# A gated cross-attention kernel: the per-batch-row code becomes a hardware loop, the key loads are cut into more transfers, and one ScalarE step moves by one tile

## The chip, the cores and the metric

The kernel runs on one core of a Trainium2 chip. The core has five engines that run their own instruction streams and meet only at semaphores: TensorE (PE, matrix products; PEld is its weight load), VectorE (DVE), ScalarE (ACT), GpSimd (POOL) and SyncE (SP), which here issues nearly all transfers; 16 DMA engines carry them out. The metric is the time of one execution on the device in microseconds (us), lower is better.

## The reference

One block on `x` (16 batch rows, 256 positions, 128 features): a cross attention to a context of 1601 keys, then a stack of six local-attention and feed-forward layers. Each result is added back through a tanh gate.

```python
def _L0_xattn_ref(q, k, v, mask, ...):          # 16 heads of 8 features
    qh = _split_heads(q @ w_q + b_q)            # (16, 16, 256, 8)
    kh = _split_heads(k @ w_k + b_k)            # (16, 16, 1601, 8)
    vh = _split_heads(v @ w_v + b_v)
    scores = einsum('bhqd,bhkd->bhqk', qh, kh) / sqrt(8)
    scores = where(mask, -1e9, scores)
    attn = softmax(scores, axis=-1)
    out = einsum('bhqk,bhkd->bhqd', attn, vh)
    return out @ w_o + b_o                      # after merging the heads

x = x + tanh(g_xattn) * _L0_xattn_ref(_layernorm(x), ctx, ctx, mask, ...)
x = x + tanh(g_ffn) * _L0_ffn_ref(_layernorm(x), ...)   # DEPTH = 6 layers
```

The change touches only the cross attention.

## The kernel before

The program has two phases. `cross_phase` computes the cross attention for 16 batch rows, some 117 us a row. `ffn_phase` then runs the six layers. The second phase is not changed, but it already has a hardware loop over the layers, made by the same helper `hinted_loop` (line 83).

**Numbers as three bfloat16 parts.** Scores need float32 accuracy. So keys and queries are each split into a high, a middle and a low bfloat16 part (`kp`, `qp`). The parts are written to DRAM (`k_scr`, `q_scr`) and read back in another layout: in `k_op[q]` (one tile for each quarter q of four heads) and `q_op` a column holds 72 numbers (3 x 3 parts x 8 features), so that one product over 72 partitions gives the score. `q_op` has two halves, used by batch rows in turn (`p`); `k_op` has only one copy of each quarter.

**Two passes.** For each head the kernel first computes scores with queries on the partitions (`b_s`, line 736) to find each query's maximum; VectorE reduces them (line 509). The negated maximum is split into three parts (`mp`, GpSimd, lines 357 to 366), and ScalarE's DMA queue writes them as three extra rows into `q_op` (line 480). In the second pass the scores are computed transposed, keys on the partitions (`b_e`, lines 750 and 754, mask first, then 75 rows with the maximum's parts), ScalarE takes the exponential (`eT`, line 436), and a product with the values accumulates in `b_pv` (line 656).

**The order of work.** A batch row has four quarters (q) of 13 key tiles (kt), so 52 steps (q, kt). `iteration(cur, nxt, prev, base)` writes out one pass over the 52 steps for each engine. It does the second pass of row `cur`, prepares row `nxt` (keys, queries, values, masks, then the first pass from step (2, 7) on, quarter 0 there, quarter 1 from (3, 7), quarters 2 and 3 from (0, 7) and (1, 7) of the next iteration), and finishes row `prev` (output product, norm). `rows` (line 224) calls `iteration` 18 times. The middle 14 calls come from an ordinary Python loop of seven turns with two rows each, so that all waits have constants as their values.

**What sits around step (0, 9).** On ScalarE, after the exponentials of the step: the first split of the keys at (0, 7) (line 451, needed by GpSimd), the three DMA issues of `mp` at kt 9 of every quarter (line 480, which wait for GpSimd's `mp_ready`), and the second split of the keys at (0, 10) (line 455). TensorE may compute the `b_e` bank of a step only when ScalarE has taken the exponential of the same bank one step earlier (`e_ready`, line 747 on).

**SyncE's order.** In an iteration: `xa`, `xb`, `x1_scr`, `xn_scr`; `k_scr`; key quarter 0 (`load_k`, line 261) once the second pass of `cur` has left quarter 0; `q_scr`; after quarter 1 is done `q_op` and key quarter 1; after quarter 2 key quarter 2; context and masks of the row after; after quarter 3 key quarter 3. Each key quarter is three transfers of 24 partitions; each `q_op` is nine transfers of 8 partitions.

Of the kernel before, what the change touches and what calls it, by code (L numbers as in the profile page):

```python
# [48 lines left out]
HX, DK = 16, 8  # L49
MROW = 9 * DK  # L50
KEYS = 1601
KT = -(-KEYS // P)
# [42 lines left out]
def cross_phase(nc, x1_scr, xn_scr, ident, identb, ins, NB):  # L95
# [6 lines left out]
    with ExitStack() as ctx:  # L102
# [66 lines left out]
        s = {n: sem(n) for n in (*per, *dma_per)}  # L169
        per.update(dma_per)  # L170
        kop_in = [sem(f"kop_in{i}") for i in range(4)]
        KOP = 3 * 16
        pool_passed = sem("pool_passed_x")
# [52 lines left out]
        def rows(eng, iteration):  # L226
# [6 lines left out]
            iteration(row(0, 0), row(1, 1), None, n0)  # L233
            for i in range(NB // 2 - 1):
                iteration(row(2 * i + 1, 1), row(2 * i + 2, 0), row(2 * i, 0), i * (2 * n2) + (n0 + n1))
                iteration(row(2 * i + 2, 0), row(2 * i + 3, 1), row(2 * i + 1, 1), i * (2 * n2) + (n0 + n1 + n2))
# [10 lines left out]
        def _(sp):  # L247
# [13 lines left out]
            def load_k(b, p, q):  # L261
                src = k_scr[p].rearrange("c (d h) k -> (c d) h k", d=DK)[:, 4 * q:4 * q + 4, :]
                for a in range(3):
                    sp.dma_start(k_op[q][24 * a:24 * a + 24, :, :], src).then_inc(kop_in[q], 16)

# [9 lines left out]
            def iteration(cur, nxt, prev, base):  # L275
# [18 lines left out]
                if nxt:  # L294
# [19 lines left out]
                    sp.wait_ge(start_in, 48)  # L314
                    sp.wait_ge(s["e_done"], count("e_done", b, 4 * KT, back=1))
                    for a in range(3):
                        for c in range(3):
                            r = 24 * a + 8 * c
                            sp.dma_start(q_op[r:r + DK, p, :, :], q_scr[p, a].rearrange("(d h) q -> d h q", d=DK)
                                         ).then_inc(s["qop_in"], 16)  # L320
                    load_k(b, p, 1)
                if nxt:
                    b, p = nxt
                    sp.wait_ge(start_in, 48)
                    sp.wait_ge(s["e_done"], count("e_done", b, 6 * KT, back=1))
                    load_k(b, p, 2)
                    sp.wait_ge(start_in, 48)
# [5 lines left out]
                    load_masks(b + 1)  # L333
                    sp.wait_ge(start_in, 48)
                    sp.wait_ge(s["e_done"], count("e_done", b, 8 * KT, back=1))
                    load_k(b, p, 3)

# [68 lines left out]
        def _(act):  # L406
# [17 lines left out]
            def iteration(cur, nxt, prev, base):  # L424
                where = uses(cur, nxt, prev)
                for q in range(4):
                    for kt in range(KT):
# [39 lines left out]
                        if prev and at == (1, 0):  # L467
                            rstd("y", prev, 1)
                        if kt == 9:

# [1199 lines left out]
```

## Time and profile before

| | |
|---|---|
| median of 3 runs | 5803.47 us (5796.96 to 5805.99) |
| profiled execution | 5805.99 us, its span 5804.2 us |
| instructions executed | 152686 |
| PE busy | 5510.9 us, 95% |
| ACT, DVE, POOL busy | 69%, 63%, 46% |
| granted PE clock, mean | 0.989 |
| cross attention | from the start to about 1990 us |
| six layers | the rest, about 619 us each |

The busy share of an engine is the sum of its instructions' times over the span. A matmul's end is modelled and matmuls overlap, so a PE that is busy need not be at its peak. In a timeline row, the number in brackets is the time that the engine was idle before the instruction, and what ended it. "issue" means that the profile shows nothing that the engine waited for. The granted clock is a share of full speed: 1.00 is 2.4 GHz, 0.50 is 1.2 GHz.

### The profile page before, as it was taken

The numbers are of one execution on the slowest core, as the hardware profiler recorded it, in microseconds if no ns is written. First come the engines' busy times: TensorE is split into PE (matmuls) and PEld (weight loads), VectorE is DVE, ScalarE is ACT, GpSimd is POOL, SyncE is SP. The second block draws the span as 40 slices with busy tenths as digits, with TensorE's granted clock in tenths as the row PEclk, the third lists the DMA queues.
The fourth block names the chain that finished last, engine by engine and source line by source line (L and its number), as shares of the span: only waits on it lengthen the run. The fifth ranks groups of instructions, "written<-read, shape, count | busy, mean of one in ns | idle before, by whom it ended". The sixth has DMA issues, their size and how long they took to land.

```text
span 5804.2 us, 152686 instructions
## 1 busy us (share of the span) xinstructions
PE 5510.9 (95%) x51848; PEld 3284.2 (57%) x51848; DVE 3647.2 (63%) x8009; ACT 4012.7 (69%) x10790; POOL 2655.6 (46%) x2284
## 2 busy tenths in 40 slices
PE   5999999999999789999999999999999999999997
PEld 2444444444444356666666666666666666666664
DVE  3666776677667456666666666666666666666664
ACT  2555555555555378787888788878887888878885
POOL 2211221122211166656566656656656665656563
PEclk9999999999999899999999999999999999999998
DMA  3232222222322133333333333333333333333332
GB/s 85 62 73 71 57 73 66 75 64 67 73 74 63 56 103 96 96 110 104 96 97 103 108 100 97 103 102 106 97 104 102 104 98 104 96 111 97 104 93 81
DMA packets 144890, 517.97 MB, mean 89 GB/s; under 512 B 29884, under 2 KB 46140, under 8 KB 125676
## 3 DMA queue, kind: packets, MB, share of 16 engines
q1 hardware_dynamic: 142572, 507.58, 30.9%
q8 instruction: 438, 7.18, 0.5%
q14 instruction: 344, 2.82, 0.2%
q10 hardware_dynamic: 1536, 0.40, 0.0%
HBM read 224.98 MB, written 30.68 MB: 44 GB/s over the span
## 4 chain that ended last, share of the span: by engine, by line
PE 44%; ACT 12%; issue 5%; DVE 2%; POOL 0%; DMA 0%; ACTq 0%; SPq 0%; DVEq 0%; POOLq 0%
PE b_qk L1442 9%; PE b_c L1483 6%; PE b_o L1401 5%; PE b_pt L1381 5%; ACT probs L1144 5%; PE b_sc L1369 4%; PE b_nv L1417 3%; PE b_qk L1453 3%; PE b_sc L1360 2%; ACT L1183 2%; ACT L79 2%; PE b_c L1513 2%; PE b_nv L1513 1%; ACT gg L1183 1%; ACT ln_n L1109 1%
## 5 line engine op out<-in xcount | busy, mean ns | idle before, releaser
L436 ACT ACTIVATE eT<-b_e 128x512 f32<-128x512 f32 (+1 forms) x1664 | 903.9, 594 | 875.6 <-PE b_e L754 755.0
L1144 ACT ACTIVATE probs<-b_sc,nb,rq 128x96 f32<-128x96 f32 (+1 forms) x3072 | 1324.7, 449 | 7.1 <-DVE nb L1277 5.9
L509 DVE CUSTOM_DVE_ANT_0 junk<-b_s,mq 128x1024 bf16<-128x1024 f32 (+1 forms) x1024 | 998.9, 990 | 373.5 <-PE b_s L736 359.4
L1068 POOL TENSOR_TENSOR probs<-probs,rsums 128x512 f32<-128x512 f32 (+1 forms) x768 | 717.8, 935 | 682.8 <-DVE rsums L1213 681.6
L1268 DVE TENSOR_REDUCE b_sc<-b_sc 128x4 f32<-128x512 f32 (+1 forms) x768 | 486.3, 633 | 820.1 <-PE b_sc L1369 819.8
L1131 ACT ACTIVATE probsT<-b_pt 128x512 f32<-128x512 f32 x768 | 456.2, 594 | 563.9 <-PE b_pt L1381 562.7
L1442 PE MATMUL b_qk<-xs,weights 128*128 128x256 f32 x3072 | 744.3, 385 | 55.1 <-ACT sq L1158 31.2
L750 PE MATMUL b_e<-mk,identb 128*128 128x512 bf16 (+1 forms) x1664 | 638.2, 384 | 21.0 <-ACT eT L436 20.1
L1144 ACT ACTIVATION_READ_ACCUMULATOR probs<-b_sc,nb,rq 128x1 f32 x3072 | 642.1, 209 | 0.0
L754 PE MATMUL b_e<-q_op,k_op 75*128 75x256 bf16 (+1 forms) x3328 | 641.5, 274 | 0.0
L1442 PEld LDWEIGHTS b_qk<-xs,weights 128*128 128x128 f32 x3072 | 557.4, 192 | 142.7 <-ACT sq L1158 43.7
L1401 PEld LDWEIGHTS b_o<-probsT,v 128*64 128x64 f32 x9216 | 373.0, 137 | 444.2 <-issue 306.9
L1247 DVE TENSOR_TENSOR rot_s<-b_qk,rot_tab 128x512 f32<-128x512 f32 x768 | 526.0, 685 | 120.8 <-PE b_qk L1442 115.0
L1037 POOL TENSOR_TENSOR kT<-kT,rot_p 128x1024 f32<-128x1024 f32 x192 | 454.8, 2369 | 303.8 <-DMA rot_p<-rot_s 291.7
L1401 PE MATMUL b_o<-probsT,v 128*64 128x64 f32 (+1 forms) x9216 | 517.8, 248 | 21.7 <-ACT probsT L1131 10.7
L736 PE MATMUL b_s<-k_op,q_op 72*128 72x512 bf16 (+1 forms) x2048 | 503.9, 342 | 27.7 <-DVE smax L509 13.7
L1158 ACT ACTIVATE sq<-b_qk 128x512 f32<-128x512 f32 x768 | 448.3, 598 | 118.4 <-DVE kT L1253 60.5
L656 PE MATMUL b_pv<-eT,vx 128*9 128x256 f32 x6656 | 519.8, 384 | 2.9 <-ACT eT L436 2.9
L1381 PE MATMUL b_pt<-ident,probs 128*128 128x128 f32 x3072 | 506.4, 288 | 0.5 <-POOL probs L1068 0.4
L1045 POOL TENSOR_TENSOR kT<-kT,rkb 128x1024 f32<-128x1024 f32 x192 | 452.5, 2357 | 107.5 <-DMA rkb<-rk_scr 107.4
L1037 POOL TENSOR_TENSOR qT<-qT,rot_p 128x1024 f32<-128x1024 f32 x192 | 453.6, 2363 | 88.1 <-DMA rot_p<-rot_s 66.3
L754 PEld LDWEIGHTS b_e<-q_op,k_op 75*128 75x128 bf16 (+1 forms) x3328 | 332.9, 100 | 253.6 <-issue 7.0
(133 smaller groups left out, 8363.1 us busy)
## 6 DMA issues: line engine op xcount, KB each, us to landing
rot_p<-rot_s SPq DMA_DIRECT2D x768, 256.0 KB, 2.4
rkb<-rk_scr SPq DMA_DIRECT2D x192, 512.0 KB, 6.4
k_op<-k_scr SPq DMA_DIRECT2D x192, 300.2 KB
v<-v SPq DMA_DIRECT2D x192, 256.0 KB, 3.5
k_scr<-kp SPq DMA_DIRECT2D x48, 400.2 KB, 3.5
weights<-in_ffn_w SPq DMA_DIRECT2D x27, 512.0 KB, 5.8
ctxT<-in_ctx SPq DMA_DIRECT2D x17, 800.5 KB, 8.5
q_op<-q_scr SPq DMA_DIRECT2D x144, 64.0 KB
```

The source lines that it names most:

```text
L436: nc.scalar.activation(eT[0:n, g % 2, i * 512:(i + 1) * 512], b_e[i][0:n, :], ACT.Exp).then_inc(s["e_ready"], 1)
L509: nc.vector.tensor_tensor_reduce(junk[:, half, 0:n], b_s[u % 2][:, 0:n], mq[:, p, qt, half * 1024:half * 1024 + n], 1.0, LOWEST, ALU.add, ...
L656: last = nc.tensor.matmul(b_pv[32 * h:32 * h + DK + 1, 0:S], vx[0:n, p, kt, 4 * q + h, :], eT[0:n, g % 2, h * S:(h + 1) * S], start=(kt == ...
L750: nc.tensor.matmul(b_e[i][0:n, :], identb[0:n, 0:n], mk[0:n, p, kt, :].unsqueeze(1).to_broadcast([n, 2, S]), start=True, stop=False, skip_ ...
L754: last = nc.tensor.matmul(b_e[i][0:n, j * S:(j + 1) * S], k_op[q][0:MROW + 3, 2 * i + j, kt * P:kt * P + n], q_op[0:MROW + 3, p, 4 * q + 2 ...
L1037: nc.gpsimd.tensor_tensor(dst, dst, rot_p[:, i % 2, :].rearrange("p (j t) -> p j t", j=4), ALU.add).then_inc(s["sum_ready"], 1)
L1068: nc.gpsimd.tensor_tensor(pu, pu, rsums[:, u % 2, :].unsqueeze(2).to_broadcast([P, 4, w]), ALU.mult).then_inc(s["pn_ready"], 1)
L1144: last = nc.scalar.activation(probs[:, t, k % 2, 2 * e + h, c0:P], b_sc[:, 512 * e + h * w:512 * e + (h + 1) * w], ACT.Exp, bias=nb[:, k % ...
L1247: nc.vector.tensor_tensor(per_block(rot_s[:, q % 2, 512 * (i % 2):512 * (i % 2 + 1)]), per_block(src), rot_tab[:, tab + 1, :].unsqueeze(1) ...
L1381: last = nc.tensor.transpose(b_pt[:, i * P:(i + 1) * P], probs[:, t, u % 2, i, :], ident[:, :])
L1401: last = nc.tensor.matmul(b_o[r, o0 + q0:o0 + q1], v[:, p, tile, vc], probsT[:, u % 2, c + q0:c + q1], start=True, stop=True, skip_group_c ...
L1442: last = nc.tensor.matmul(b_qk[:, 512 * (i % 2) + x * S:512 * (i % 2) + (x + 1) * S], weights[:, c0:c0 + P], xs[:, p, :], start=True, stop ...
```

## The change

Four edits, all in `cross_phase`:

1. The seven turns of two batch rows become a hardware loop on every engine. Wait values that depend on the row are then computed in registers, and the loop ends in a compare-and-branch that is taken six times.
2. A key quarter is loaded by nine transfers of 8 partitions instead of three of 24. The bytes are the same.
3. SyncE's order and waits: `q_op` no longer waits for quarter 1 of the current row but for the end of the row before it (`back=2`). Key quarter 2 goes behind the loads of context and masks. Key quarter 1 keeps its wait, now behind `q_op`.
4. ScalarE issues the three `mp` transfers at kt 10 instead of kt 9.

```diff
-        KOP = 3 * 16
+        KOP = 9 * 16
...
-            for i in range(NB // 2 - 1):
+            with hinted_loop(nc, eng, 0, NB // 2 - 1) as i:
                 iteration(row(2 * i + 1, 1), row(2 * i + 2, 0), row(2 * i, 0), i * (2 * n2) + (n0 + n1))
                 iteration(row(2 * i + 2, 0), row(2 * i + 3, 1), row(2 * i + 1, 1), i * (2 * n2) + (n0 + n1 + n2))
...
             def load_k(b, p, q):
-                src = k_scr[p].rearrange("c (d h) k -> (c d) h k", d=DK)[:, 4 * q:4 * q + 4, :]
                 for a in range(3):
-                    sp.dma_start(k_op[q][24 * a:24 * a + 24, :, :], src).then_inc(kop_in[q], 16)
+                    for c in range(3):
+                        r = 24 * a + 8 * c
+                        sp.dma_start(k_op[q][r:r + DK, :, :],
+                                     k_scr[p, c].rearrange("(d h) k -> d h k", d=DK)[:, 4 * q:4 * q + 4, :]
+                                     ).then_inc(kop_in[q], 16)
...
-                    sp.wait_ge(s["e_done"], count("e_done", b, 4 * KT, back=1))
+                    sp.wait_ge(s["e_done"], count("e_done", b, 8 * KT, back=2))
                     for a in range(3):
                         for c in range(3):
                             r = 24 * a + 8 * c
                             sp.dma_start(q_op[r:r + DK, p, :, :], q_scr[p, a].rearrange("(d h) q -> d h q", d=DK)
                                          ).then_inc(s["qop_in"], 16)
+                    sp.wait_ge(start_in, 48)
+                    sp.wait_ge(s["e_done"], count("e_done", b, 4 * KT, back=1))
                     load_k(b, p, 1)
                 if nxt:
                     b, p = nxt
-                    sp.wait_ge(start_in, 48)
-                    sp.wait_ge(s["e_done"], count("e_done", b, 6 * KT, back=1))
-                    load_k(b, p, 2)
+
                     sp.wait_ge(start_in, 48)
                     sp.wait_ge(s["vx_ready"], count("vx_ready", b, 4))
                     load_ctx(b + 1)
...
                     load_masks(b + 1)
-                    sp.wait_ge(start_in, 48)
-                    sp.wait_ge(s["e_done"], count("e_done", b, 8 * KT, back=1))
-                    load_k(b, p, 3)
+                if nxt:
+                    b, p = nxt
+                    for q in (2, 3):
+                        sp.wait_ge(start_in, 48)
+                        sp.wait_ge(s["e_done"], count("e_done", b, 2 * KT * (q + 1), back=1))
+                        load_k(b, p, q)
...
-                        if kt == 9:
+                        if kt == 10:
```

On ScalarE, steps (0, 7) to (0, 10) of a batch row before (`kp` the two key splits, `eT` the exponentials, `q_op<-mp` the transfers of the maximum's parts):

```order
L451 ACTIVATE kp<-kf 128x1601
L436 ACTIVATE eT<-b_e 128x512 x4
L480 DMA q_op<-mp 1x4x256 x3
L436 ACTIVATE eT<-b_e 128x512 x2
L455 ACTIVATE kp<-kf 128x1601
L436 ACTIVATE eT<-b_e 128x512 x2
```

The same place in the loop body now, from the last exponentials of step (0, 9) on:

```order
L442 ACTIVATE eT<-b_e 128x512
L439 REGISTER_ALU
L441 REGISTER_ALU
L442 ACTIVATE eT<-b_e 128x512
L439 REGISTER_ALU
L442 ACTIVATE eT<-b_e 128x512
L460 REGISTER_ALU
L461 ACTIVATE kp<-kf 128x1601
L482 ISA
L484 ISA
L486 DMA q_op<-mp 1x4x256 x3
L439 REGISTER_ALU
```

The three transfers stood between the exponentials of steps 9 and 10, ahead of the second key split; now they stand behind that split. Register instructions (REGISTER_ALU, and ISA where it computes a wait value) stand ahead of most waits.

On TensorE, the end of the loop body, where the code is now left by a branch (`b_s` is the first pass, `b_e` and `b_pv` the second):

```order
L755 REGISTER_ALU
L756 MATMUL b_e<-mk,identb 65x512
L760 MATMUL b_e<-q_op,k_op 65x256 x2
L662 MATMUL b_pv<-eT,vx 9x256 x4
L656 REGISTER_ALU
L662 MATMUL b_pv<-eT,vx 9x256 x4
L234 REGISTER_ALU
L234 COMPARE_AND_BRANCH
L742 MATMUL b_s<-k_op,q_op 128x512
```

The branch goes back to a `BRANCH_PREFETCH_HINT`, one register instruction and the first `b_s` products. The body of two batch rows has 370 register instructions on TensorE, 336 on ScalarE, 199 on VectorE.

## Rows read from the trace of the kernel before

**Rows 1.** Window of the steady cross attention: busy PE PEld DVE ACT POOL, clock, DMA.
```profile
140.00:1900.00 1760.00, 1734.63 (x13758) 780.63 (x13754) 1234.32 (x2433) 943.29 (x1726) 346.65 (x387) 1.00 0.28 68
```

**Rows 2.** Waits of PE, 140 to 1900 us: total us, times, longest.
```profile
PE b_e L750 <- ACT eT L436: 15.0, 17, 1.1
```

**Rows 3.** Timeline of ScalarE: start us, us, instruction, [idle before, what ended it].
```profile
123.95 1.82 ACTq L480 DMA_DIRECT2D q_op<-mp  x3
125.88 1.08 ACT L436 ACTIVATE eT<-b_e 128x512 f32<-128x512 f32 x2 [5.74 <-issue]
...
247.10 1.82 ACTq L480 DMA_DIRECT2D q_op<-mp  x3
249.03 1.08 ACT L436 ACTIVATE eT<-b_e 128x512 f32<-128x512 f32 x2 [3.85 <-issue]
250.00 1.54 ACT L455 ACTIVATE kp<-kf 128x1601 bf16<-128x1601 f32 x1
```

**Rows 4.** Timeline of GpSimd: the last instruction of the maximum's split.
```profile
246.68 0.39 POOL L366 CAST mp<-mres 4x256 bf16<-4x256 f32 x1 [0.17 <-POOL mres L363]
```

**Rows 5.** Timeline of TensorE, steps (0, 10) to (1, 0) of one row.
```profile
246.42 0.38 PE L754 MATMUL b_e<-q_op,k_op 75*128 75x256 bf16 x2
...
249.68 0.39 PE L750 MATMUL b_e<-mk,identb 128*128 128x512 bf16 x1 [1.01 <-ACT eT L436]
...
252.23 0.38 PE L750 MATMUL b_e<-mk,identb 65*65 65x512 bf16 x1
...
254.54 0.38 PE L750 MATMUL b_e<-mk,identb 128*128 128x512 bf16 x1
```

**Rows 6.** Timeline of TensorE: three longer idle times.
```profile
126.53 0.39 PE L750 MATMUL b_e<-mk,identb 128*128 128x512 bf16 x1 [3.43 <-ACT eT L436]
...
1948.40 0.39 PE L750 MATMUL b_e<-mk,identb 128*128 128x512 bf16 x1 [1.73 <-ACT eT L436]
...
3240.13 0.30 PE L1360 MATMUL b_sc<-lmask,identb 64*64 64x256 bf16 x4 [2.48 <-issue]
```

**Rows 7.** Windows behind those idle times: the clock is the third number from the end.
```profile
127.60:141.20 13.60, 13.60 (x62) 5.01 (x62) 4.41 (x9) 6.06 (x11) 5.89 (x2) 0.50 0.47 143
1950.40:1960.50 10.10, 10.10 (x55) 3.21 (x53) 0.42 (x1) 4.63 (x8) 0.00 (x0) 0.50 0.00 1
3240.60:3243.90 3.30, 3.30 (x21) 2.62 (x14) 2.46 (x6) 1.64 (x2) 0.66 (x1) 0.50 0.60 189
5100.00:5103.40 3.40, 3.12 (x29) 2.52 (x30) 3.07 (x7) 2.70 (x6) 0.14 (x1) 1.00 0.50 169
```

**Rows 8.** Line 892, the layer loop's branch: ns min/median/max, first and last start.
```profile
L892 PEldq COMPARE_BRANCH  x5: 88/3028/3259, 3236.4 to 5713.9; - x5
L892 ACTq COMPARE_BRANCH  x5: 44/49/76, 3236.7 to 5714.2; - x5
```

**Rows 9.** Windows, line 1483 alone: 400 us unrolled, 400 us in the loop.
```profile
2150.00:2550.00 400.00, 39.88 (x160) 28.75 (x160) 1.00 0.32 96
2760.00:3160.00 400.00, 40.21 (x162) 28.75 (x160) 1.00 0.33 98
```

**Rows 10.** Timeline of SyncE's queue: transfer issues.
```profile
43.70 1.14 SPq L264 DMA_DIRECT2D k_op<-k_scr  x3
...
51.92 2.98 SPq L319 DMA_DIRECT2D q_op<-q_scr  x9
...
283.50 3.01 SPq L319 DMA_DIRECT2D q_op<-q_scr  x9
```

**Rows 11.** Timeline of TensorE: the first products of the first pass.
```profile
62.63 1.50 PE L736 MATMUL b_s<-k_op,q_op 72*128 72x512 bf16 x4 [12.68 <-issue]
```

**Rows 12.** Windows: `k_op` quarter 0 with `q_scr` under way; `q_op` alone. DMA share before last.
```profile
273.80:279.60 5.80, 5.80 (x52) 2.88 (x51) 3.13 (x7) 3.12 (x6) 5.22 (x6) 1.00 0.75 163
284.90:286.90 2.00, 2.00 (x19) 0.83 (x17) 1.23 (x4) 1.12 (x3) 0.00 (x0) 1.00 0.48 66
```

**Rows 13.** Timeline of VectorE: the row maximum taken at step (2, 7).
```profile
298.16 0.17 DVE L588 TENSOR_TENSOR smax<-smax 128x8 f32<-128x8 f32 x1
```

## The prediction

> **What bounds the kernel now.** I read the busy table first, then windows over the cross attention, since the change touches that phase alone. In the steady stretch from 140 to 1900 us PE is busy for 1734.6 of 1760 us, with DVE at 70% and ACT at 54% [rows 1]. PE sets the pace, and the most that any edit there can win is the 25 us in which it is idle. The list of waits says what ends them: 15.0 us are waits of the `b_e` bank for ScalarE's exponential, 17 times, at most 1.1 us [rows 2]. No transfer is among PE's releasers there. So the reader asks of each edit: does it touch this one wait, or does it put something new on PE?
>
> The timelines show where the wait comes from. At step (0, 9) ScalarE issues the three `mp` transfers, but GpSimd finishes `mp` only at 246.68 + 0.39 = 247.07 us [rows 4]. So the issue starts at 247.10 and takes 1.82 us, and ScalarE has then been idle for 3.85 us before the exponential of step 10 at 249.03 [rows 3]. PE was free for the `b_e` products of step 11 at 248.67 and starts them at 249.68, 1.01 us late [rows 5]. This comes back once in each of the 14 rows of the steady stretch. In the row before them it is worse: ScalarE idle 5.74 us, PE idle 3.43 us [rows 3, 6]. Behind it the granted clock is at the lower level (1.2 GHz) for 13.6 us, with PE busy all the time [rows 7], which loses 6.8 us more.
>
> **Edit 4, kt 9 to 10.** ScalarE now takes the exponentials of step 10 and the key split (1.54 us, [rows 3]) before it asks for `mp`. The second `b_e` bank of step 10 is complete at 246.8 [rows 5], so the exponentials end by 247.4, the split by 248.9, and `mp` is ready by then: no waiting is left, only 1.82 us of issue, to 250.7. The exponential of step 11 ends at 250.7 + 0.6 + 0.1 = 251.4. PE, not held at step 11, wants the bank of step 12 at 252.23 - 1.01 = 251.2 [rows 5]. The stall shrinks from 1.0 to 0.2 us: 14 x 0.8 = 11 us won. In the first full row the same sum gives `mp` at 123.9, issue to 125.8, exponential to 126.5, and PE wanting it at 123.1 + 2.55 = 125.65: 0.85 us instead of 3.43. That wins 2.6 us, and as idle times of 1.0 us left the clock at 1.00 [rows 1], the 6.8 us as well: 9.4 us. The `mp` rows reach `q_op` 1.9 us later. PE needs them at (1, 0), now 254.54 - 0.8 = 253.7 [rows 5], and the last issue ends at 250.7, so 3.0 us are left for a 2 KB write. Bounds of this edit: nothing, if the stall only moves to step 12, and 14 x 1.0 + 3.4 + 6.8 = 24 us. I take 20.4.
>
> **Edit 1, the loop's branch.** The cross attention shows no such branch, but the layers have one from the same helper, also with a prefetch hint. ACT's takes 0.05 us, PE's a median of 3.03 us (its shortest, 0.088, is the exit) [rows 8]. PE then sits idle for 2.48 us, released by "issue" [rows 6]; the other three taken edges look the same. Here six edges are taken, each in a stretch where PE has no slack: 6 x 2.5 = 15 us.
>
> The clock adds to that. After three of the four edges of the layers it falls for some 3.3 us (0.50 in the third window, 1.00 in the fourth, the edge that was spared [rows 7]): 1.7 us lost, 1.3 on average. In the cross attention recovery took longer: an idle time of only 1.73 us was followed by 10.1 us at 0.50, and 3.43 us by 13.6 [rows 6, 7]. So the loss of an edge lies between 0 and 6.8 us. The two nearest rows are the layers' (same idle, other work) and the 1.73 us one (same work, nearly the idle time), 1.3 and 5.1; I take their mean, 3.3 with rounding. An edge then costs 5.8 us, six cost 35. The bounds are 6 x 2.5 = 15 and 6 x 9.3 = 56.
>
> The Trainium skill speaks against this edit too. Its page "Runtime: NRT & Kernel Launch", section "Instruction fetch mechanics", says that a taken branch to a target outside the buffered blocks stalls until that block is fetched, on whichever engine, and advises unrolling. By that rule all five engines would pay some 3 us at an edge; PE still sets the end, so the sum would be the same 35 us. The trace agrees for PE alone. The Trainium skill's page "Advanced Engine Details and Errata", section "Control Flow Timing", prices a compare-and-branch at about 108 ns; by that, as an estimate, six edges would come to 0.65 us, and the time would be that of the first rival below. The 3.03 us of [rows 8] contradict it for PE in this kernel.
>
> **Edit 1, the register values.** 370 register instructions per two batch rows on PE, 2590 in seven turns. The layers again give a measure: 400 us of the unrolled layer hold 160 products of line 1483, 400 us in the loop hold 162 [rows 9]. The looped code is not slower, so a register instruction is done there while earlier products still run. Here they stand closer: the 1760 us of [rows 1] hold 15 rows, 117 us each, so one register instruction comes per 2 x 117 / 370 = 0.63 us. In the layers it is one per 1.6 us (392 in the 16 rows of a layer, 16 of the 160 products belonging to a row, so 40 us each). Since the measured effect there is nothing or a gain, I take 0. The far bound has all of them exposed at 44 ns, the shortest sequencer step in the rows (ACT's branch, [rows 8]): 2590 x 0.044 = 114 us. That is a rival.
>
> **Edits 2 and 3, the transfers.** A transfer of 24 partitions keeps 12 of the 16 engines busy: the DMA share is 0.75 while key quarter 0 is loaded. One of 8 partitions keeps 8: the share is 0.48 while `q_op` is [rows 12]. So a key quarter takes 72 pieces over 8 engines instead of 12, 9 deep instead of 6. A quarter is 0.92 MB; at the 163 GB/s of the first window it takes 5.7 us, and with 8 engines instead of 12 half as long again, 8.5: 3 us longer. In the steady rows this is hidden. `q_scr` queues behind quarter 0 and `q_op` behind `q_scr`; `q_op` no longer waits for quarter 1 of the row, which had held it to 283.5 [rows 10], so it still goes out near 283, and with the 10.7 us that passed in the start-up between its issue and PE's start [rows 10, 11] it is there by 294. The first pass needs it at step (2, 7), 298.2 [rows 13]. Quarters 1 to 3 are needed 20 steps, some 45 us, after their issue. Moving quarter 2 behind context and masks changes nothing, because those waits end earlier than its own. SyncE issues 24 more transfers a row at 0.38 us [rows 10], 9 us in a queue that waits most of the row. In the start-up nothing hides it: quarter 0 is issued at 43.7, `q_op` at 51.9, and PE's first pass begins at 62.6 when `q_op` has landed, after 12.7 us of idleness [rows 10, 11]. There it comes 3 us later: +3 (bounds 0, and 5 with the longer issue of six more transfers in full).
>
> **The sum.** 35 - 20.4 + 3 = +17.4 us on the profiled execution's 5806.0 us, so 5823.4. The median of the runs is 2.5 us lower, so 5821. The forecast's own range: 5801 with no clock loss (15 - 20.4 + 3 = -2), 5842 with 6.8 us at every edge (+38), 5849 if the first row's clock also still falls.
>
> **The rivals.**
> - *The hint works on PE here*, as it does on the other four engines. For it: only one engine of five misses, and a body of other length may lie otherwise. Against it: it missed four times in four in the same program. Then the edges cost next to nothing, and 3 - 20.4 = -17.4 gives 5786. This is the case on the faster side; it decides wherever PE's branch takes under about 0.3 us.
> - *Register values on PE's path.* ScalarE has 336 of them per two rows, and the handoffs exponential to `b_e` are tight at step 12 and in the start-up. Against it: [rows 9]. It decides once a fifth of them is exposed: 23 us, 5844; all of them, 5935.
> - *The stall only moves to step 12.* ScalarE's work between (0, 7) and (0, 12) is the same in sum; only 2 us of waiting go. Then edit 4 gives nothing: 5821 + 20 = 5841.
> - *`q_op` or a key quarter is late* because eight engines carry it all. The margin at (2, 7) is 4 us, and 3 us of delay may not all be covered by the earlier issue; if other traffic takes it and a row waits 2 us, 14 x 2 gives 5849.
>
> **How the numbers follow.** Forecast 0.60, hint works 0.20, register values 0.08, stall moves 0.07, late transfers 0.05. A measurement of this kernel tells about 0.2%, 11.6 us, from no change, so the limits are 5792 and 5815. Of the forecast's 0.60 about 0.14 lies within (edges without much clock loss) and 0.01 below; of the first rival 0.01 within; of the last three 0.03 within. Faster 0.20, same 0.18, slower 0.62. The range 5786 to 5849 takes in the first rival's value and the forecast's own range, and leaves out the worst of the last three.
>
> **What would show it.** PE's COMPARE_BRANCH at the new loop's line near 3 us, six times, with PE idle about 2.5 us behind each at "issue"; if it is short, the first rival holds. PEclk below 1.00 after each edge, for 3 to 14 us. The pitch of a batch row away from an edge 0.8 us shorter than the 117.3 us of before, the wait of `b_e` for `eT` down from 15.0 us to about 3, and no clock drop around 127 to 141 us. The first `b_s` product at about 65.6 us. A PE wait that names a transfer, or a row pitch that has grown away from the edges, would prove me wrong.

## The result: 1.6% slower, and where the profile after shows it

The changed kernel takes 5892.7 us (median of 4 runs, 5880.8 to 5910.2), the kernel before 5800.2 us beside it: ratio 1.0164, 95% interval 1.0131 to 1.0196. That is 92 us more. "Slower" was forecast, but at 5821 us, and the measured time lies 44 us above the range of 5786 to 5849. The profiled execution took 5897.7 us with a span of 5895.9.

The waits of TensorE from 140 to 2000 us, kernel after (engine, what it waited with and for: us in total, times, longest) answer to [rows 2]:

```profile
PE b_e L756 <- DMA q_op<-mp: 41.8, 21, 4.1
PE b_s L742 <- issue: 7.2, 6, 1.4
...
PE b_e L756 <- ACT eT L442: 0.9, 1, 0.9
```

and so does the line of the page's costliest groups (busy us, mean ns | idle before, and what ended most of it):

```profile
L756 PE MATMUL b_e<-mk,identb 128*128 128x512 bf16 (+1 forms) x1664 | 656.9, 395 | 53.2 <-DMA q_op<-mp 41.8
```

The same two views of the kernel before, the wait from 140 to 2000 us too:

```profile
PE b_e L750 <- ACT eT L436: 16.7, 18, 1.7
L750 PE MATMUL b_e<-mk,identb 128*128 128x512 bf16 (+1 forms) x1664 | 638.2, 384 | 21.0 <-ACT eT L436 20.1
```

Three things are read here. The wait of `b_e` for ScalarE, 16.7 us in this stretch before, is gone but for one of 0.9: edit 4 did what it was meant to. The six loop edges stand at `b_s` with 7.2 us in all. And a new first line names a transfer, which I had said would prove me wrong: the write of the maximum's parts (`mp`, in what follows the mask write) into `q_op`.

The same kernel's timeline where this wait comes back (start us, us, engine, instruction, [idle before, what ended it]):

```profile
273.92 2.99 SPq L265 DMA_DIRECT2D k_op<-k_scr  x9
277.01 1.29 SPq L313 DMA_DIRECT2D q_scr<-qp  x3
282.00 1.83 ACTq L486 DMA_DIRECT2D q_op<-mp  x3
289.36 3.28 SPq L322 DMA_DIRECT2D q_op<-q_scr  x9
289.86 0.39 PE L756 MATMUL b_e<-mk,identb 128*128 128x512 bf16 x1 [2.68 <-DMA q_op<-mp]
290.31 0.38 PE L756 MATMUL b_e<-mk,identb 128*128 128x512 bf16 x1
292.23 0.63 PE L756 MATMUL b_e<-mk,identb 128*128 128x512 bf16 x1
```

ScalarE's issue ends at 283.8, TensorE wants the rows at 287.2 and gets them at 289.9. The product that takes 0.38 us takes 0.63 two microseconds later: the clock. The kernel's windows (clock third from the end, DMA share, GB/s):

```profile
274.00:276.00 2.00, 2.00 (x19) 0.89 (x17) 1.55 (x5) 1.09 (x2) 0.00 (x0) 1.00 0.47 96
...
278.00:280.00 2.00, 2.00 (x19) 1.06 (x18) 1.23 (x2) 1.08 (x2) 1.67 (x4) 1.00 0.81 139
...
282.00:284.00 2.00, 2.00 (x22) 0.85 (x16) 0.96 (x3) 0.59 (x2) 0.69 (x1) 1.00 0.62 90
284.00:286.00 2.00, 2.00 (x18) 1.12 (x18) 1.66 (x6) 1.13 (x3) 0.00 (x0) 1.00 0.45 64
286.00:288.00 2.00, 1.18 (x13) 0.24 (x11) 1.45 (x3) 1.03 (x2) 0.00 (x0) 1.00 0.31 48
...
292.00:300.00 8.00, 8.00 (x37) 2.56 (x35) 3.23 (x6) 2.39 (x4) 0.00 (x0) 0.50 0.70 101
...
140.00:1900.00 1760.00, 1704.28 (x13015) 759.30 (x13016) 1155.49 (x2304) 903.70 (x1643) 335.17 (x368) 0.96 0.36 65
```

The key quarter issued at 273.9 is under way until 287: its 72 pieces run from 274.8 to 287.3, 12.5 us, where before they ran from 272.9 to 279.0, 6.1 us. The mask write is issued in the middle, and its first piece starts only at 287.7, behind the last piece of the quarter; before, the quarter ended 0.4 us behind the issue. The last semaphore update of the mask write comes at 289.74, and TensorE starts 0.12 us later. Behind the stall the clock is at its lower level (1.2 GHz) though TensorE is busy all the time. The last line answers to [rows 1]: busy 30 us less, and the mean clock 0.96 where it had been 1.00. From the transfer records I take the landing of the last mask write, from the start of its issue to the end of its last record. Its last semaphore update comes later still (280.67 behind 279.70 in the kernel before, 289.74 behind 288.60 here). Before, 63 of the 64 groups of three took 1.3 to 1.6 us, and one 1.7. After, those for step group 2 (issued in group 1) took 3.3 to 5.8 us in 14 rows, those for group 3 up to 5.6 us in half of the rows, and the very first 8.7.

The start moved too. After:

```profile
67.60 1.50 PE L742 MATMUL b_s<-k_op,q_op 72*128 72x512 bf16 x4 [18.74 <-issue]
...
106.49 0.59 PE L756 MATMUL b_e<-mk,identb 128*128 128x512 bf16 x1 [8.76 <-issue]
```

The first pass begins 5.0 us later than in [rows 11], and the second has another 8.8 us of idleness ahead of it, again at the mask write behind key loads. From the first exponential of one row to the next it is 125.2 us on average from the third row to the fifteenth, against 117.7 before. The 14 steady rows together are 103.6 us longer, the start is 13.2, and the first and last row are 14.7 shorter, mostly since edit 4 took their stalls: 102 us to the last exponential. The layers take the time they took, but for some 10 us less at their end, where the clock was at its lower level for 26 us in place of 47.

### The profile page after: what moved, and what is told of

It is laid out like the page before. It is cut to its first block, busy times and chain, and to the rows that moved or that the text cites. A ratio compares the mean times of both kernels' runs of the same rounds, so it can differ in the third digit from the quotient of the medians.

```text
span 5895.9 us, 158903 instructions
## 1 busy us (share of the span) xinstructions
PE 5562.7 (94%) x51848; PEld 3300.2 (56%) x51848; DVE 3635.5 (62%) x8009; ACT 4014.3 (68%) x10790; POOL 2651.8 (45%) x2284
## 3 DMA queue, kind: packets, MB, share of 16 engines
q14 instruction: 370, 3.03, 0.2%
## 4 chain that ended last, share of the span: by engine, by line
PE 45%; ACT 11%; issue 5%; DVE 2%; POOL 0%; ACTq 0%; DMA 0%; DVEq 0%; SPq 0%; POOLq 0%
PE b_qk L1448 9%; PE b_c L1489 6%; PE b_pt L1387 5%; PE b_o L1407 5%; ACT probs L1150 4%; PE b_sc L1375 4%; PE b_qk L1459 4%; PE b_nv L1423 3%; PE b_sc L1366 2%; PE b_c L1519 2%; ACT L1189 2%; ACT L79 2%; PE b_nv L1519 1%; ACT ln_n L1115 1%; ACT gg L1189 1%
## 5 line engine op out<-in xcount | busy, mean ns | idle before, releaser
L756 PE MATMUL b_e<-mk,identb 128*128 128x512 bf16 (+1 forms) x1664 | 656.9, 395 | 53.2 <-DMA q_op<-mp 41.8
L760 PE MATMUL b_e<-q_op,k_op 75*128 75x256 bf16 (+1 forms) x3328 | 660.7, 280 | 0.0
L1253 DVE TENSOR_TENSOR rot_s<-b_qk,rot_tab 128x512 f32<-128x512 f32 x768 | 526.0, 685 | 123.2 <-PE b_qk L1448 117.7
L742 PE MATMUL b_s<-k_op,q_op 72*128 72x512 bf16 (+1 forms) x2048 | 517.6, 351 | 39.4 <-issue 25.9
L662 PE MATMUL b_pv<-eT,vx 128*9 128x256 f32 x6656 | 533.5, 393 | 3.9 <-ACT eT L442 3.9
```

The source lines that it names most:

```text
L662: last = nc.tensor.matmul(b_pv[32 * h:32 * h + DK + 1, 0:S], vx[0:n, p, kt, 4 * q + h, :], eT[0:n, g % 2, h * S:(h + 1) * S], start=(kt == ...
L756: nc.tensor.matmul(b_e[i][0:n, :], identb[0:n, 0:n], mk[0:n, p, kt, :].unsqueeze(1).to_broadcast([n, 2, S]), start=True, stop=False, skip_ ...
L760: last = nc.tensor.matmul(b_e[i][0:n, j * S:(j + 1) * S], k_op[q][0:MROW + 3, 2 * i + j, kt * P:kt * P + n], q_op[0:MROW + 3, p, 4 * q + 2 ...
L1253: nc.vector.tensor_tensor(per_block(rot_s[:, q % 2, 512 * (i % 2):512 * (i % 2 + 1)]), per_block(src), rot_tab[:, tab + 1, :].unsqueeze(1) ...
```

## The experiments

First one edit at a time was undone in the changed kernel, then each was made alone, then in pairs, and then the suspected transfer was taken apart. Ratios and differences are to the kernel before on the same chip (medians 5796 to 5802 us there); "landing" and "pitch" (row to row, the third row to the fifteenth) are read as above. In the kernels without the loop, the profile names no releaser for a wait on the mask write and calls it "issue". Those that I count as such all end 0.1 us behind the last semaphore update of a mask write.

### Undoing one part of the changed kernel

Edit 2 undone, back to three loads of 24 partitions:

```
-        KOP = 9 * 16
+        KOP = 3 * 16
...
-                    for c in range(3):
-                        r = 24 * a + 8 * c
...
+                    sp.dma_start(k_op[q][24 * a:24 * a + 24, :, :], src).then_inc(kop_in[q], 16)
```

> The changed kernel with edit 2 undone: three transfers of 24 partitions per key quarter. Theory Q (queue): nine transfers of 8 partitions keep the same eight engines busy for 12.5 us a quarter, and the 2 KB transfers of the maximum's parts, one partition each, queue behind them; so the 41.8 us of PE waits for q_op<-mp go, with most of the clock drops behind them and the 13 us in the start-up. Expected 5805 us (5797 to 5818). Theory L (late issue): step 10 is simply too late for these transfers, whatever the key loads do; then most of the 41.8 us stay and the time is above 5860. Theory B (loop): the loop is the cause; above 5870.

Measured 5808.2 us, ratio 1.0023 (1.0010 to 1.0036): 84 us come back. The wait on the mask write fell from 41.8 to 9.9 us, its landings at group 2 to 1.6 to 3.5 us. So the loss hangs on the shape of the key loads.

Edit 4 undone:

```
-                        if kt == 10:
+                        if kt == 9:
```

> The changed kernel with edit 4 undone: the maximum's transfers are issued at step 9 again. Q: they still land some 4 to 5 us after their issue, but are issued one step (about 2 us) earlier, against waits of 2 us on average; the waits fall from 41.8 to about 8 us, while the stall at step (0, 11) comes back (15 us and about 10 in the first full row). Expected 5840 us (5825 to 5860). L: waits go to nothing, landing after 1.3 us, 5825. B: 5885.

Measured 5912.4 us, 1.0204 (1.0187 to 1.0221). A miss of 72 us: one step more of margin (about 2 us) does not cover a landing that is 5.7 to 7.5 us here, 31.6 us of waits on the mask write remain, and ScalarE's 23.1 us are back beside them. So edit 4 is worth some 20 us in the changed kernel too.

Edit 1 undone (`with hinted_loop(...) as i` back to `for i in range(NB // 2 - 1)`):

> The changed kernel with the loop undone (edits 2, 3 and 4 stay). Q and L: only the six edges go, each 1.2 us idle plus a clock drop of 6.8 us at half speed behind four of six, 21 us together: 5871 us (5862 to 5882). B: near 5805.

Measured 5875.0 us, 1.0146 (1.0122 to 1.0170): the loop costs some 18 us in the changed kernel by the medians, near my corrected price. The intervals of the two kernels overlap, so its size is not settled here.

### One part alone on the kernel before

Edit 2 alone:

```
-        KOP = 3 * 16
+        KOP = 9 * 16
```

> The kernel before with edit 2 alone. Q: start-up longer by about 13 us; the maximum's transfers land up to 5 us after their issue where a key load is under way, but with the issue at step 9 PE waits for few of them: 5825 us (5812 to 5845). L: 5803 to 5810, since issue at step 9 is early enough and the loads do not matter. B: 5803.

Measured 5879.0 us, 1.0146 (1.0129 to 1.0163): +80 us where I had 25. The transfers that I had priced at a 3 us later start carry most of the regression. Its mask writes for group 2 land in 3.6 to 7.5 us; the pitch is 120.9 us and the first exponential 12.5 us later. (Its profiled execution was 13 us faster than its median.) The wait on the mask write stands in its list, from 140 to 2000 us, as

```profile
PE b_e L753 <- issue: 18.6, 12, 2.5
```

Edit 4 alone:

> The kernel before with the fourth edit alone: ScalarE starts the mask DMAs behind key tile 10 in place of 9; the loop over rows stays unrolled and each key quarter stays three loads of 24 partitions. Both theories, the queue one (the time of the changed kernel is lost where the mask write lands behind key loads that run on fewer DMA engines) and the one that the later issue itself is what hurts, start from what the profile of before shows: in it every mask write landed 1.3 to 1.7 us after its last issue, and 15.0 us of TensorE's waits stood on ScalarE's transpose copy, with 3.43 us in the first full row. Queue theory: the 15.0 us and the first row's stall go, the write has 3.0 us from its last issue to its use and takes 1.3, so no wait on the mask DMA comes in: 5799 - 20 = 5779 us, 5772 to 5790. Later-issue theory: waits of 1 to 2 us on the mask DMA come in at three or four steps a row, about 40 us with the slower clock behind them: 5820 us or more. The second edit alone cost 80 us and the changed kernel without it stood at +9, of which the six loop edges are about 20, so the queue theory has 5779 to 5790.

(What it calls the transpose copy is the exponential.)

Measured 5758.1 us, 0.9937 (0.9924 to 0.9950): 38 us faster than before, the best kernel of the study, and 21 us better than expected. All landings are 1.3 to 1.5 us. Where the second half of the gain was is seen in the waits of TensorE's weight loads, in the same stretch of 140 to 2000 us. The kernel before:

```profile
PEld b_e L750 <- ACT eT L436: 53.7, 137, 2.2
```

with edit 4 alone, and below it that kernel's window against [rows 1]:

```profile
PEld b_e L750 <- ACT eT L436: 12.8, 33, 1.1
```

```profile
140.00:1900.00 1760.00, 1751.17 (x14000) 796.37 (x13999) 1242.70 (x2475) 961.23 (x1756) 347.22 (x390) 1.00 0.28 68
```

The three issues had delayed the exponential in each of the four step groups, not only at (0, 11). From step to step the exponentials show 1.22 us won in group 0 and some 0.27 in each of the other three, 2.0 us a row. TensorE's own list shows 16.7 us of this, where the 14 steady rows got 28 us shorter.

Edit 1 alone:

> The kernel before with the first edit alone: seven turns of two rows as a loop whose back edge stands six times; everything else as before. Price of an edge on TensorE by the trace of the changed kernel: 1.0 to 1.4 us idle and, behind four of six, 6.8 us at half clock, that is about 3.5 us an edge: 5799 + 21 = 5820 us, 5810 to 5830. Rival (registers): semaphore targets that are now computed from a register cost time at every wait of every engine: then the time is well over 5830 and waits marked issue stand in the middle of rows, not at the six edges. Rival (edges cost their idle time alone, the clock is taken from elsewhere): 5799 + 7 = 5806 us.

Measured 5819.6 us, 1.0041 (1.0029 to 1.0053), as expected, but made up differently. Its branch line, and its waits of TensorE from 140 to 2000 us:

```profile
L234 PEldq COMPARE_BRANCH  x7: 88/853/1180, 454.2 to 1882.9; - x7
```

```profile
PE b_e L750 <- ACT eT L436: 22.2, 38, 1.7
PE b_s L736 <- issue: 4.4, 6, 1.0
```

TensorE's branch takes 0.85 us here (1.38 in the changed kernel), not the 3.03 of [rows 8], and only one edge of six has a lower clock behind it. Two rows together are 2.3 us longer, of which 0.9 lies at the edge. The rest lies inside the rows, where ScalarE's work computed from registers stands ahead of an exponential; the waits of `b_e` for ScalarE rose from 16.7 us (to 2000) to 22.2. So register values do cost some 0.7 us a row, 10 us in all. The layers, where [rows 9] had shown no cost, did not carry over. That these 10 us are the register instructions is read from where they lie; no run takes them apart from the loop.

Edit 3 alone:

> The kernel before with the third edit alone: the order of SyncE's loads (the query load waits two rows back in place of one, key quarter 1 starts behind it, quarters 2 and 3 behind context and masks). Theory A: nothing waits for these loads, their order is worth nothing while a key quarter takes 6 us: 5799 us, within 10. Theory B: earlier or bunched loads put more work ahead of the mask write on the lowest DMA engine (landing at the steps of slot 2 well over 1.7 us) or ahead of context and masks (context landed after 20.1 us in the changed kernel, 8.5 before), and this part alone is 10 to 30 us slower.

Measured 5801.0 us, 1.0008 (0.9999 to 1.0017), with landings at group 2 of 1.3 to 1.9 us: theory A, and a first trace of B.

Twice the transfers on the same twelve engines:

```
+                    for j in range(2):
+                        r = 24 * a + 12 * j
+                        sp.dma_start(k_op[q][r:r + 12, :, :], src[12 * j:12 * j + 12]).then_inc(kop_in[q], 16)
```

> The kernel before with each key quarter as six loads of 12 partitions in place of three of 24: twice the issues and queue entries, but the same 12 DMA engines and the same 72 pieces of 8 KB and more. It parts the two things that the second edit changed at once, which alone cost 80 us. Engine theory (8 engines in place of 12 are what costs): a piece still takes about 0.95 us, a quarter 6 to 7 us, the mask write lands in 1.3 to 1.7 us, and the time is that of before, 5799 us, 5792 to 5810. Issue theory (more DMAs and their bookkeeping cost): about half of the second edit's 80 us, 5825 to 5850 us, with mask landings over 2 us though 12 engines share the load.

Measured 5807.4 us, 1.0023 (1.0014 to 1.0032), pitch 117.7 us as before. The time is that of the engine theory, but the transfers are not: a piece takes 1.49 us (median) where it took 0.95, and quarter 0 of the row at 283 us takes 9.1 us, not 6.1, with twelve engines. So slower pieces do not come from eight engines. The landings at group 2 grew with it, to 2.2 to 4.8 us, which behind tile 9 is still in time: no wait on the mask write stands in its list. More transfers alone lengthen the landing; they don't reach the 5 to 7.5 us that edit 2 has in most rows. The 11 us are the start (first exponential 9.2 us later).

### Pairs

> The kernel before with the third and the fourth edit: the new order of SyncE's loads and the mask DMAs behind tile 10, three loads a key quarter, no loop. The parts alone gave +5 us (order) and -38 us (tile 10) against 5796 us. The changed kernel with three loads (edits 1, 3 and 4) stood at +9 us where the single parts sum to +24 + 5 - 38 = -9, so 18 us are an interaction. Theory O (order and tile 10 interact): the new order makes the mask write of the third step land in 1.3 to 1.9 us, which behind tile 9 costs nothing and behind tile 10 lies in the 3 us that are left; then this kernel is 5796 + 5 - 38 + 10 or more = 5775 to 5785 us with waits on the mask DMA. Theory L (the loop interacts with the rest): this kernel is at the sum, 5763 us, 5758 to 5770, and the mask DMA is waited for nowhere; then loop and tile 10 together, run beside it, carry the 18 us.

Measured 5792.2 us, 0.9985 (0.9975 to 0.9994). That is 25 us above the sum of the two parts (5 - 38): theory O in kind, 7 us over its range, of which 5 are the kernel before, slower on this chip. Its timeline at one row:

```profile
382.82 3.61 SPq L319 DMA_DIRECT2D q_op<-q_scr  x9
...
383.26 1.80 ACTq L483 DMA_DIRECT2D q_op<-mp  x3
...
390.81 0.38 PE L753 MATMUL b_e<-mk,identb 128*128 128x512 bf16 x1 [2.30 <-issue]
```

Before, `q_op` went out at 283.50 [rows 10], 5 us after the mask write of that row. The new order sends its nine 8-partition transfers out 0.4 us ahead of it, and behind tile 10 there is no room for them: the mask write's last semaphore update comes at 390.72.

> The kernel before with the first and the fourth edit: the loop over rows and the mask DMAs behind tile 10. Sum of the parts alone: 5796 + 24 - 38 = 5782 us. Theory O (the 18 us by which edits 1, 3 and 4 together exceed their sum come from order and tile 10): 5782 us, 5776 to 5788, mask writes land in 1.3 us. Theory L (the loop is part of it: half of the key loads, those of every second row, are issued at the loop's edge together with others): 5792 us or more, with waits on the mask DMA in every second row.

Measured 5778.2 us, 0.9956 (0.9939 to 0.9973): loop and tile 10 add up (-14 as a sum, -22 measured, which its interval takes in), so theory O holds. The mask writes for group 0 land in 1.7 to 1.9 us in every second row, and none is waited for.

### Is it the mask write, or eight engines anywhere?

SyncE holds every key quarter back until a mask write has landed, nine loads as in edit 2:

```
+                    sp.wait_ge(s["mrow_in"], count("mrow_in", b, 48 * 3, back=1))
                     load_k(b, p, 0)
...
+                    sp.wait_ge(s["mrow_in"], count("mrow_in", b, 48 * 4, back=1))
                     load_k(b, p, 1)
...
+                    sp.wait_ge(s["mrow_in"], count("mrow_in", b, 48))
                     load_k(b, p, 2)
                     load_k(b, p, 3)
```

The order changes with it: `q_scr` goes ahead of quarter 0, and quarters 1 to 3 go behind `q_op`, the context and the masks.

> The kernel before with the second edit alone, nine loads of 8 partitions a key quarter, but SyncE holds each quarter back until a mask write has landed: quarter 0 until the write for the third step has, quarter 1 until that for the fourth has, quarters 2 and 3 until that for the next row's first step has. Number of loads, partitions, engines and bytes are those of the second edit, which alone cost 80 us. Queue theory (the loss is the single-partition mask write waiting on the lowest DMA engine behind key pieces): every mask write but the first lands in 1.3 to 2 us, the rows go back to a pitch of 117.7 us from 120.9, and what stays is the later start: 5796 + 12 = 5808 us, 5800 to 5820. Rival (eight engines at 1.3 us a piece slow other traffic, or more issues cost by themselves, wherever they lie): the rows stay at 120 us or more and the time at 5850 us or more.

Measured 5876.9 us, 1.0129 (1.0112 to 1.0146): nothing came back. Its waits of TensorE, and one of their places in the timeline:

```profile
PE b_s L742 <- DMA q_op<-q_scr: 54.4, 14, 6.1
PE b_e L756 <- ACT eT L442: 10.3, 12, 1.0
```

```profile
312.65 1.01 PE L742 MATMUL b_s<-k_op,q_op 72*128 72x512 bf16 x2 [5.58 <-DMA q_op<-q_scr]
```

Every mask write landed in 1.3 us and none was waited for, as the queue theory has it, but quarter 0 and `q_op` now miss the first pass of the next row, which begins at step group 2. I had left that need out. The run says what the old order was balanced on, and decides nothing between the theories.

> The same held-back nine loads with the mask DMAs behind tile 10. Queue theory: with no key piece ahead of it the mask write lands in 1.3 us of the 3 that are left behind tile 10, so the fourth edit's gain of 38 us comes in full and the second edit costs its start alone: 5796 + 12 - 38 = 5770 us, 5762 to 5780. Rival as above: 5815 us or more.

Measured 5894.5 us, 1.0160 (1.0143 to 1.0177), with 84.3 us of the same wait: faster rows only make those transfers later still.

So quarter 0 was parted from the others, with no wait added (`q == 0` in the first kernel, `q != 0` in its counterpart):

```
+                if q == 0:
...
+                    for a in range(3):
+                        sp.dma_start(k_op[q][24 * a:24 * a + 24, :, :], src).then_inc(kop_in[q], 16)
+                    return
```

> The kernel before with the second edit on three quarters of the keys only: quarter 0 stays three loads of 24 partitions, quarters 1, 2 and 3 are nine loads of 8. Holding all quarters back made every mask write land in 1.3 us, and put 54 us of waits on query and key loads that came too late in their place, so it did not decide. Here nothing is late: quarter 0 is the one load that is under way when the mask write of the third step goes out. Queue theory: that write lands in 1.3 to 2 us, the rows have a pitch of 117.7 us, and 5800 + 0 to 15 (the later start) comes out: 5800 to 5815 us. Rival (eight engines cost wherever they are used, since the other three quarters still use them): three quarters of the 80 us, about 5860 us.

> The counterpart: quarter 0 as nine loads of 8 partitions, quarters 1, 2 and 3 as before. Queue theory: the mask write of the third step lands in 5 to 7.5 us as with the whole second edit, and nearly all of the 80 us are there: 5865 us, 5850 to 5885. Rival: a quarter of the 80 us, about 5820 us.

Measured: quarter 0 with three loads and the others with nine 5830.7 us, 1.0051 (1.0034 to 1.0067); the counterpart 5862.4 us, 1.0107 (1.0090 to 1.0124). Of 80 us the one quarter carries 61, the three others 29 (90 together, 10 more than the whole edit). With quarter 0 alone on eight engines the group 2 writes of the 14 rows land in 3.8 to 7.5 us and all others in 1.3. In each of the 14 rows the first piece of that write starts between 0.9 us ahead of the end of quarter 0's last piece and 0.6 us behind it. Its timeline and the window behind:

```profile
277.50 2.98 SPq L270 DMA_DIRECT2D k_op<-k_scr  x9
280.58 1.29 SPq L318 DMA_DIRECT2D q_scr<-qp  x3
282.40 1.80 ACTq L488 DMA_DIRECT2D q_op<-mp  x3
...
292.40 0.38 PE L758 MATMUL b_e<-mk,identb 128*128 128x512 bf16 x1 [2.44 <-issue]
```

(the write's last semaphore update: 292.31)

```profile
292.00:302.00 10.00, 9.60 (x49) 3.28 (x50) 3.66 (x7) 3.47 (x6) 0.00 (x0) 0.58 0.65 94
```

With quarter 0 spared the group 2 landings are 1.3 to 1.5 us, and yet 29 us are lost, 14 more than the most that the queue theory had for the later start (the first exponential comes 7.0 us later). Its own timeline on ScalarE shows a second way, which I had not thought of:

```profile
429.20 3.18 ACTq L488 DMA_DIRECT2D q_op<-mp  x3
432.49 1.09 ACT L444 ACTIVATE eT<-b_e 128x512 f32<-128x512 f32 x2 [3.17 <-issue]
...
433.14 0.39 PE L758 MATMUL b_e<-mk,identb 128*128 128x512 bf16 x1 [1.38 <-ACT eT L444]
```

The three issues take 3.18 us in place of 1.82 (the third alone 1.65), and the next exponential waits for them. In this kernel 14 of the 16 groups of issues for step group 3 take 2.4 to 3.4 us; in the kernel before they all take 1.8 but one. Quarter 1, sent behind `q_op` at 412, is still under way at that moment: the DMA share (last but one) of this kernel is

```profile
424.00:428.00 4.00, 4.00 (x37) 1.79 (x35) 2.43 (x6) 2.17 (x4) 1.48 (x4) 1.00 0.40 51
...
430.00:431.00 1.00, 1.00 (x12) 0.32 (x11) 0.53 (x2) 0.00 (x0) 0.00 (x0) 1.00 0.81 102
431.00:432.00 1.00, 0.76 (x4) 0.21 (x3) 0.27 (x1) 0.00 (x0) 0.00 (x0) 1.00 0.14 11
```

and the third issue ends at 432.4, a microsecond behind it. Why issues stay at 1.8 us beside quarter 0 and stretch beside quarter 1 stays open. Since this way exists, the 29 us of the three other quarters are not shown to be late mask writes.

> The changed kernel with quarter 0 alone back at three loads of 24 partitions. In the changed kernel the mask write lands late at the third step (3.3 to 5.8 us, behind quarter 0) and also at the fourth (up to 5.6 us, behind quarter 1, which its new order issues right behind the query load). With all quarters back at three loads it stood at 5808 us, with none at 5893 us. Queue theory: the third step's write is at 1.6 to 3.5 us again, the fourth's stays late in half of the rows at 1 to 2.5 us each with the slower clock behind them: 5830 us, 5815 to 5850. Rival (cost in proportion to the quarters on eight engines): 5872 us.

Measured 5805.6 us, 1.0014 (1.0002 to 1.0026), below the range I gave. In the changed kernel the one quarter is worth 87 of the 92 us, and the three others on eight engines cost nothing beside it: with all four back at three loads it had taken 5808.2. The late landings at group 3 went with it (1.3 to 1.9 us), though quarter 1 still has nine loads. So they had followed from quarter 0, probably by way of `q_scr` and `q_op`, which wait behind it and hold quarter 1 back. At its start the first pass is on time (62.5 us), but the first mask write still lands in 9.0 us, and TensorE is idle as long at it. Some 6 us of waits on the mask write are left in the rows.

## Why the prediction was wrong, point by point

Alone, and against the kernel before, the edits gave (1 to 4) +24, +80, +5 and -38 us; edits 3 and 4 together cost 25 more than their sum. That adds to +96, against +92 measured.

- **Edit 2, the failed step.** The sum had +3 us; it is +80. "With 8 engines instead of 12 half as long again, 8.5" was low (12.5 us measured): it took the 0.95 us of a piece as fixed, and in the changed kernel the median is 1.39. The six loads on twelve engines have 1.49, so this is not the number of engines. What the two have in common is one piece for each engine and transfer where there were two; why such pieces are slower stays open. The words that `q_op` "still goes out near 283" failed with it: it went out at 289.4. But the real gap is that I asked of each key quarter only who needs the quarter. I never asked what else is written meanwhile. The words "the last issue ends at 250.7, so 3.0 us are left for a 2 KB write" treat the write as alone in the queues. Its landing was readable in the trace of before (1.3 us nearly everywhere), as was the quarter that ended just ahead of it. A small write that shares its engines with every key load is short only as long as it meets none.
- **The Trainium skill** has the rule that would have led there. The landing went from 1.3 us to 3.3 to 5.8 as the load went from twelve engines to eight and from 6.1 us to 12.5. The Trainium skill's page "DMA: Bandwidth & Descriptors", section "Why a DMA increments its semaphore by 16 and not by 1", says that a transfer uses the largest number of engines up to 16 that divides the outermost size other than 1 on both sides, and always the lowest-numbered ones: 12, 8 and, for a mask row of four heads, 4. The traces agree on the counts: each mask write has four completion records of 4 bytes, and on SyncE's queue there are 36 more such records for each key quarter after (29500 in all against 27196), as 9 x 8 against 3 x 12 has it; the six loads have 29500 too, as 6 x 12. By that rule the four engines of every mask write are among those of every key load. The Trainium skill's same page, section "Queues, rings and completion order", adds that the completion write lands only after every earlier write of that engine, across its queues. Here this second rule adds little: the data pieces themselves start late, and the completion records follow within 0.03 us at group 2. Which engine a piece ran on is not in the trace; the starts behind quarter 0's last piece agree, and the runs with quarter 0 alone changed show that it is this overlap. That the engines are the same ones rests on the Trainium skill's page.
- **Edit 4.** Forecast -20.4, measured -38, right in direction and step: the wait went from 15.0 us to one of 0.6, the first row's 3.43 us and its 13.6 us of lower clock went. The term was too small because I read TensorE's own waits and not those of its weight loads: 2.0 us a row, not 0.8.
- **Edit 1.** Forecast +35, measured +24 alone and some +18 in the changed kernel. The mechanism is there (branch slow on TensorE alone, idle at the six edges), but an edge cost 0.7 to 1.4 us of idleness, not 2.5, and in the loop alone one clock drop in six. Register values, taken as 0, cost some 10 us by where the time lies.
- **Edit 3.** Taken as nothing and alone nothing (+5, interval touching 1). With edit 4 it costs 25, since it moves `q_op` onto the mask write. I had priced each against the kernel before, never one against the other.
- **Start-up.** Forecast +3, measured 13 to the first exponential: 5.0 to the first pass, the rest for the mask write again. The parts belong to different quarters: with quarter 0 alone on eight engines the first pass is 5.7 us late and no wait follows, with the other three alone it is on time and TensorE is then idle for 8.3 us at the mask write.
- **The clock.** From 140 to 1900 us the changed kernel has 157 us at the lower level, the kernel before had 5. The waits listed for TensorE grew by some 36 us and the steady rows by 103, so each microsecond waited cost nearly three. The 152 us more at half speed account for some 76 of them. My range for edges had this factor. The one rival with a stall in every row (14 x 2 us) was priced without it, which is why the range was too narrow.
- **The rivals.** "`q_op` or a key quarter is late", given 0.05 and 5849 us, was nearest: the right resource, the wrong transfer.

## What to carry to other kernels

When a transfer's shape changes, list every small write that is in flight beside it and how late it may land, and don't take the time of a piece as fixed; the price is paid by the one with the least margin, not by the transfer that was changed. Price edits against each other where one narrows a margin (here tile 10 in place of 9) that another uses up. On a TensorE that is busy all the time, read the waits of its weight loads too, and count a stall in every row at two to three times its length; here the one edit that takes such a stall away is 38 us faster when left alone.

## What the runs showed of the hardware that was not expected

- In the changed kernel the granted clock falls behind most stalls of 1.1 to 4.1 us of a TensorE that is otherwise busy, and stays at its lower level for 3.4 to 13.7 us; with quarter 0 alone on eight engines, in ten of the fourteen steady rows.
- The same hinted branch costs TensorE 3.03 us in the layers, 1.38 in the changed cross attention and 0.85 with the loop alone, and the other four engines 0.05 to 0.07 us.
- ScalarE's three transfer issues, 1.8 us nearly everywhere before, take up to 3.4 us while nine 8-partition loads behind nine others are under way. The cause was not settled.
- The same 72 pieces of a key quarter take 0.95 us each (median) as three transfers of 24 partitions, 1.49 as six of 12, and 1.39 as nine of 8. The cause was not settled.
